# Linear attention stage: the batches interleaved, the sum of the keys from a ones column in the values, the quotient formed with features on the partitions

### What does this kernel compute?

```python
Q = relu(x @ Wq.T + bq) * decay      # decay over the position, 16 heads of 32
K = relu(x @ Wk.T + bk) * decay
V = x @ Wv.T + bv
KV = einsum('bhnd,bhne->bhde', K, V)
Ksum = K.sum(axis=2)
Z = 1.0 / (einsum('bhnd,bhd->bhn', Q, Ksum)[..., None] + 1e-6)
out = einsum('bhnd,bhde->bhne', Q, KV) * Z
return out.reshape(b, n, h * d) @ Wo.T + bo
```

### What does the change do?

The stage is written out flat, without loops, with all 16 token blocks resident and a ring of six banks. The values carry a column of ones behind every 128 features, so that the product of keys and values has the sum of the keys in its column 128. These sums are spread over the 32 columns of their head by the same mask as the key-value sums. With them as weights the denominators come out as [feature, token], 512 tokens wide, and so does the numerator; their quotient is what the output projection takes as weights. On TensorE the next batch's transposes stand between the key-value sums and the denominators, its keys and values between denominators and numerator, and its queries between numerator and output projection. VectorE takes the reciprocal of 128 x 512 denominators four times a batch, with the next batch's key additions in between. The first key projection waits for its own weights alone. Removed lines that the kernel above shows are cut.

```diff
@@ -1383,7 +1383,10 @@
 LIN_EPS = 1e-6
 
 
-def linear_attention(nc, x_in, wq, wk, wv, wo, bq, b_rows, decay_row, decay_col, same_head, own_head, ident, x_out):
+def linear_attention(nc, x_in, wq, wk, wv, wo, bq, b_rows, decay_row, decay_col, same_head, ident, x_out):
...
@@ -1391,49 +1394,47 @@
...
-        same, own = s.sb("same", [P, KD, P]), s.sb("own", [P, KD, HEADS])
-        ones, eps, pause = s.sb("ones", [P, HEADS]), s.sb("eps", [P, 1]), s.sb("pause", [P, 1])
+        same = s.sb("same", [P, KD, P])
+        eps, pause = s.sb("eps", [P, 1]), s.sb("pause", [P, 1])
         id_sb = s.sb("id", [P, P])
-        rows = [s.sb(f"rows{i}", [P, TB, D]) for i in range(2)]
+        x_tok = s.sb("x", [P, NT, D])
         xT = s.sb("xT", [P, KD, SEQ])
         qT, q_pos = s.sb("qT", [P, KD, SEQ]), s.sb("q_pos", [P, KD, SEQ])
-        k_pre, kd, v = s.sb("k_pre", [P, TB, D]), s.sb("kd", [P, TB, D]), s.sb("v", [P, TB, D])
-        kv, ksum = s.sb("kv", [P, KD, P]), s.sb("ksum", [P, KD, HEADS])
-        den, z = s.sb("den", [P, TB, HEADS]), s.sb("z", [P, TB, HEADS])
-        mix, mixT = s.sb("mix", [P, TB, D]), s.sb("mixT", [P, KD, SEQ])
-        stats, mv = s.sb("stats", [P, TB, 6]), s.sb("mv", [P, TB, 2])
-        std, rstd = s.sb("std", [P, TB]), s.sb("rstd", [P, TB])
-
-        ring = s.ps("ring", [P, 4, BANK])
-        small = s.ps("small", [P, 3, BANK])
-
...
-        x_loaded = [s.sem(f"x_in{i}") for i in range(2)]
+        k_pre, kd, v = s.sb("k_pre", [P, TB, D]), s.sb("kd", [P, TB, D]), s.sb("v", [P, TB, KD, P + 1])
+        kv, ksum = s.sb("kv", [P, KD, P]), s.sb("ksum", [P, KD, P])
+        z, mixT = s.sb("z", [P, KD, SEQ]), s.sb("mixT", [P, KD, SEQ])
+        stats, mv = s.sb("stats", [P, NT, 6]), s.sb("mv", [P, NT, 2])
+        std, rstd = s.sb("std", [P, NT]), s.sb("rstd", [P, NT])
+
+        BANKS = 6
+        ring = s.ps("ring", [P, BANKS, BANK])
+        small = s.ps("small", [P, 2, BANK])
...
 
...
-        uses = [(kind, i) for kind in ("xT", "k", "v", "q", "mix", "mixT", "out") for i in range(TB)]
-        PER, BANKS = len(uses), 4
...
+        project = lambda kind, b: [(kind, TB * b + i) for i in range(TB)] * (b < BATCH)
+        uses = project("xT", 0) + project("k", 0) + project("v", 0) + project("q", 0)
+        for b in range(BATCH):
+            uses += project("xT", b + 1) + project("den", b) + project("k", b + 1) + project("v", b + 1)
+            uses += project("num", b) + project("q", b + 1) + project("out", b)
+        place = {use: j for j, use in enumerate(uses)}
+        by_dve = [kind not in ("xT", "q") for kind, _ in uses]
+        taken_by = [sum(d == by_dve[j] for d in by_dve[:j + 1]) for j in range(len(uses))]
+
+        def taken(eng, kind, i):
+
+            j = place[kind, i]
+            eng.wait_ge(dve_took if by_dve[j] else act_took, taken_by[j])
+
+        def filled(eng, kind, i):
+
+            j = place[kind, i]
+            eng.wait_ge(full, j + 1)
             return ring[:, j % BANKS, :]
...
@@ -1441,189 +1442,209 @@
...
-            sp.dma_start(rows[0][:, :, :], x_in[0]).then_inc(x_loaded[0], 16)
-            for dst, src in ((wk_sb, wk), (wv_sb, wv), (wq_sb, wq), (wo_sb, wo), (same, same_head), (own, own_head)):
+            sp.dma_start(x_tok[:, 0:TB, :], x_in[0]).then_inc(x_loaded[0], 16)
+            sp.dma_start(wk_sb[:, :, :], wk).then_inc(k_in, 16)
+            sp.dma_start(bias[:, :, :], b_rows.partition_broadcast(P)).then_inc(w_in, 16)
+            for dst, src in ((wv_sb, wv), (wq_sb, wq), (same, same_head)):
                 sp.dma_start(dst[:, :, :], src).then_inc(w_in, 16)
             for dst, src in ((bq_sb, bq), (row, decay_row.partition_broadcast(P)), (col, decay_col)):
                 sp.dma_start(dst[:, :], src).then_inc(w_in, 16)
-            sp.dma_start(bias[:, :, :], b_rows.partition_broadcast(P)).then_inc(w_in, 16)
-            sp.dma_start(rows[1][:, :, :], x_in[1]).then_inc(x_loaded[1], 16)
-            with sp.Fori(0, BATCH // 2 - 1) as pair:
...
+            sp.dma_start(x_tok[:, TB:2 * TB, :], x_in[1]).then_inc(x_loaded[1], 16)
+            sp.dma_start(wo_sb[:, :, :], wo).then_inc(w_in, 16)
+            for b in range(2, BATCH):
+                sp.dma_start(x_tok[:, TB * b:TB * b + TB, :], x_in[b]).then_inc(x_loaded[b], 16)
+            for b in range(BATCH):
                 sp.wait_ge(norm_done, TB * b + TB)
-                sp.dma_start(x_out[b], rows[i][:, :, :]).then_inc(stored, 16)
+                sp.dma_start(x_out[b], x_tok[:, TB * b:TB * b + TB, :]).then_inc(stored, 16)
             sp.wait_ge(stored, 16 * BATCH)
...
         @block.tensor
         def _(pe):
             pe.wait_ge(id_in, 16)
-            pe.wait_ge(set_up, 2)
-            with pe.Fori(0, BATCH // 2) as pair:
...
+            def bank(kind, i):
+
+                j = place[kind, i]
+                if j >= BANKS:
+                    taken(pe, *uses[j - BANKS])
+                return ring[:, j % BANKS, :]
+
+            def turn(b):
+                if b < BATCH:
+                    pe.wait_ge(x_loaded[b], 16)
...
+                            mm = pe.transpose(out[:, k * P:(k + 1) * P], x_tok[:, t, k * P:(k + 1) * P], id_sb[:, :])
...
-                    for kind, w in (("k", wk_sb), ("v", wv_sb)):
...
+            def by_token(kind, b, w):
+                if b < BATCH:
+                    for t in range(TB):
+                        out = bank(kind, TB * b + t)
+                        taken(pe, "xT", TB * b + t)
+                        for k in range(KD):
+                            mm = pe.matmul(out, xT[:, k, t * P:(t + 1) * P], w[:, k, :], start=(k == 0), stop=(k == KD - 1))
+                        mm.then_inc(full, 1)
...
+            def queries(b):
+                if b < BATCH:
...
-                    taken(pe, b, at("v", TB - 1))
...
-                            pe.matmul(small[:, 0, m * P:(m + 1) * P], kd[:, t, m * P:(m + 1) * P], v[:, t, m * P:(m + 1) * P],
-                                      start=(t == 0), stop=(t == TB - 1))
-                    for m in range(KD):
-                        for t in range(TB):
-                            mm = pe.matmul(small[:, 1, m * HEADS:(m + 1) * HEADS], kd[:, t, m * P:(m + 1) * P], ones[:, :],
-                                           start=(t == 0), stop=(t == TB - 1))
...
+            def key_values(b):
+                pe.wait_ge(k_ready, TB * b + TB)
+                taken(pe, "v", TB * b + TB - 1)
+                for m in range(KD):
+                    at = m % 2 * (P + 1)
                     for t in range(TB):
...
+                        mm = pe.matmul(small[:, m // 2, at:at + P + 1], kd[:, t, m * P:(m + 1) * P], v[:, t, m, :],
+                                       start=(t == 0), stop=(t == TB - 1))
+                mm.then_inc(kv_full, 1)
+
+            def transposed(kind, b, w):
+                for m in range(KD):
+                    out = bank(kind, TB * b + m)
+                    mm = pe.matmul(out, w[:, m, :], q_pos[:, m, :], start=True, stop=True)
+                    mm.then_inc(full, 1)
+
+            turn(0)
+            pe.wait_ge(k_in, 16)
+            by_token("k", 0, wk_sb)
+            pe.wait_ge(w_in, 8 * 16)
+            by_token("v", 0, wv_sb)
+            queries(0)
+            for b in range(BATCH):
+                key_values(b)
+                turn(b + 1)
+                pe.wait_ge(kv_ready, 2 * b + 2)
+                pe.wait_ge(decayed, KD * b + KD)
+                transposed("den", b, ksum)
+                by_token("k", b + 1, wk_sb)
+                by_token("v", b + 1, wv_sb)
+                transposed("num", b, kv)
+                queries(b + 1)
+                for t in range(TB):
+                    out = bank("out", TB * b + t)
+                    if t == 0:
+                        taken(pe, "num", TB * b + TB - 1)
+                    for k in range(KD):
+                        mm = pe.matmul(out, mixT[:, k, t * P:(t + 1) * P], wo_sb[:, k, :], start=(k == 0), stop=(k == KD - 1))
+                    mm.then_inc(full, 1)
...
         def _(act):
-            act.wait_ge(w_in, 10 * 16)
             act.wait_ge(set_up, 2)
-            with act.Fori(0, BATCH // 2) as pair:
...
+            turned(0)
+            act.wait_ge(w_in, 8 * 16)
+            keys(0)
+            queries(0)
+            for b in range(BATCH):
+                turned(b + 1)
+                keys(b + 1)
+                queries(b + 1)
+                act.wait_ge(mv_ready, TB * b + TB)
+                act.activation(std[:, TB * b:TB * b + TB], mv[:, TB * b:TB * b + TB, 1], ACT.Sqrt, bias=eps[:, :]).then_inc(std_ready, 1)
...
         def _(pool):
-            pool.wait_ge(w_in, 10 * 16)
-            with pool.Fori(0, BATCH // 2) as pair:
...
+            pool.wait_ge(w_in, 8 * 16)
+            for b in range(BATCH):
+                for m in range(KD):
+                    taken(pool, "q", TB * b + m)
+                    if b:
```

(204 more changed lines are left out.)

9 lines of the change are left out of this document (removed).

### What did one profiled run look like?

How to read it: one execution, slowest core, us unless ns; L and a number is a source line. 1 busy time by engine, 2 the same in 40 slices (tenths; PEclk the granted TensorE clock), 3 DMA queues, 4 the chain that set the end, 5 groups by cost and what they waited for, 6 DMA issues and landing times. The chain is left out here.

```text
span 4896.9 us, 42306 instructions
## 1 busy us (share of the span) xinstructions
PE 4302.1 (88%) x15255; PEld 2193.5 (45%) x15255; DVE 2598.6 (53%) x3522; ACT 1567.1 (32%) x2879; POOL 1302.3 (27%) x674
## 2 busy tenths in 40 slices
PE   8888888898878999999999999995996898999555
PEld 3554544544533444444444444443563465444222
DVE  6977977977944444444454444442001112566655
ACT  4325325325313333333333333331221111455311
POOL 1542543533632322232223222220332010000000
PEclk9999999999999999999999999996998898899777
DMA  3001001001021111111111111006333201000200
GB/s 123 0 26 61 1 35 52 1 35 44 1 82 50 46 42 41 32 53 32 35 32 56 40 32 40 32 20 227 63 65 98 92 17 51 22 20 18 115 34 17
DMA packets 58752, 230.54 MB, mean 47 GB/s; under 512 B 8448, under 2 KB 10240, under 8 KB 46272
## 3 DMA queue, kind: packets, MB, share of 16 engines
q1 hardware_dynamic: 49824, 207.52, 11.9%
q0 software_dynamic: 8736, 20.45, 2.3%
HBM read 183.38 MB, written 44.56 MB: 47 GB/s over the span
## 5 line engine op out<-in xcount | busy, mean ns | idle before, releaser
L921 POOL TENSOR_TENSOR lat_prob<-lat_prob,lat_inv 128x1024 f32<-128x1024 f32 x256 | 479.5, 1895 | 1348.4 <-DVE lat_inv L957 1348.4
L398 POOL TENSOR_TENSOR ssm_w_in<-ssm_w_in,ssm_c_all 128x1024 f32<-128x1024 f32 x224 | 554.4, 2482 | 459.4 <-PE ssm_y L268 249.3
L268 PE MATMUL ssm_y<-ssm_w_in,ssm_id 128*128 128x512 f32 x1024 | 482.1, 598 | 11.6 <-DVE ssm_w_in L398 7.0
L258 PE MATMUL ssm_dbx<-ssm_diag,ssm_dtuT 128*128 128x256 f32 x1536 | 374.1, 387 | 113.6 <-DVE ssm_w_in L461 110.6
L461 DVE TENSOR_TENSOR_SCAN ssm_w_in<-ssm_work,ssm_dbx 128x512 f32<-128x512 f32 x384 | 442.6, 1200 | 49.7 <-ACT ssm_work L381 37.1
L770 PE MATMUL lat_proj<-lat_probT,lat_kv 128*128 128x512 f32 x1024 | 453.0, 595 | 0.0
L860 ACT ACTIVATE lat_prob<-lat_score,lat_nmax 128x1024 f32<-128x1024 f32 x256 | 285.4, 1115 | 449.4 <-DVE lat_nmax L952 449.3
L963 DVE COPY lat_probT<-lat_turned 128x512 f32<-128x512 f32 x256 | 176.7, 690 | 466.1 <-PE lat_turned L806 466.1
L381 ACT ACTIVATE ssm_work<-ssm_dt,ssm_a 128x512 f32<-128x512 f32 x512 | 331.1, 713 | 263.5 <-DVE ssm_w_in L461 263.5
L258 PEld LDWEIGHTS ssm_dbx<-ssm_diag,ssm_dtuT 128*128 128x128 f32 x1536 | 288.8, 191 | 254.5 <-DVE ssm_w_in L461 175.4
L952 DVE TENSOR_REDUCE lat_nmax<-lat_score 128x1 f32<-128x1024 f32 x256 | 301.3, 1219 | 137.5 <-PE lat_score L794 137.5
(11 more groups left out here) (313 smaller groups left out, 5796.8 us busy)
## 6 DMA issues: line engine op xcount, KB each, us to landing
lat_w_query<-in_lat_query SPq DMA_DIRECT2D x32, 512.0 KB, 3.2
lat_w_rank<-in_lat_rank SPq DMA_DIRECT2D x32, 448.0 KB, 3.3
ssm_c_all<-bc_rows SPq DMA_DIRECT2D x12, 1024.0 KB, 9.7
lat_w_wide<-in_lat_wide SPq DMA_DIRECT2D x32, 384.0 KB, 3.0
lat_fold_o<-folds SPq DMA_DIRECT2D x24, 512.0 KB, 3.6
moe_up_w<-in_moe_up SPq DMA_DIRECT2D x8, 1408.0 KB, 19.8
ssm_w_in<-in_ssm_in SPq DMA_DIRECT2D x5, 2048.0 KB, 9.0
rou_route<-in_route SPq DMA_DIRECT2D x8, 1024.0 KB, 14.4
```

The costliest lines, as they stand in the source:

```text
L258: mm = pe.matmul(dbx_ps[:, i % 2, t, :, :].rearrange("p n a -> p (n a)"), dtuT[:, n % 2, t, :], diag[:, t, DIAG.index(j), :, :].rearrange( ...
L268: mm = pe.matmul(y_ps[:, n % 2, :], id_sb[:, :], hc[g % 2][:, i, :], start=(j == 0 and i == 0), stop=(j == DUOS - 1 and i == 1))
L398: return eng.tensor_tensor(hc[g % 2], h[g % 2], c_all[:, 2 * j:2 * j + 2, :], ALU.mult)
L921: pool.tensor_tensor(prob[:, q % 2, h, :], prob[:, q % 2, h, :], inv[:, q, h:h + 1].broadcast_to([P, CTX]), ALU.mult).then_inc(scaled, 1)
```

### How long did it take before?

| | |
|---|---|
| time, median of 3 runs | 4897.79 us (4894.34 to 4902.02) |
| the profiled execution's own time | 4898.7 us |
| its span | 4896.9 us |
| PE busy | 4302.1 us (88%) |
| DVE busy | 2598.6 us (53%) |
| ACT busy | 1567.1 us (32%) |
| POOL busy | 1302.3 us (27%) |
| mean granted TensorE clock | 0.947 |

### What happened to the run time?

Change in run time: -0.95%.

| | before | after |
|---|---|---|
| median | 4896.77 us (4894.34 to 4902.02, 4 runs) | 4851.05 us (4848.81 to 4853.52, 4 runs) |
| span of the profiled execution | 4896.9 us | 4848.3 us |
| PE busy | 4302.1 us | 4257.0 us |
| DVE busy | 2598.6 us | 2656.0 us |
| mean granted TensorE clock | 0.947 | 0.952 |

The ratio is 0.9905, 95% interval 0.9892 to 0.9917: 45.7 us faster, where 40 were forecast. The stage, from its first transfer to the first of the next stage, went from 350.1 us (3799.53 to 4149.64) to 302.1 us (3794.37 to 4096.49), so 48.0 us less. The two profiles also differ outside it: the stages ahead ended 5.2 us earlier, and the stage behind took 456.3 us for 451.6. So the spans of the two profiles differ by 48.6 us, and the medians by 45.7.

What follows compares the result with a forecast made beforehand. TensorE's own work was taken to bound the kernel where the change acts. 46 us over four batches plus 10 at the start minus 16 in the last gave 40 us, so 4858 us, range 4846 to 4871.

Steps and rivals of the forecast that it cites:

- The work on TensorE: Each batch, key-value sums to output projection: 18.3 us of matmuls and transposes replaced by 6.9 us of products, giving back 11.4 us.
- Small waits and the slower clock after the last gap about cancel what the interleaved transposes save: TensorE across the batches: small waits and slower clock were taken to offset the transposes' saving, so no term entered the sum.
- The reciprocals hidden in three batches and exposed in the last: VectorE, 13.5 us a batch: covered by next batch's keys and values in three batches; in the last, 16 us go back.
- the way in which the time could have come out slower: VectorE's order exposes reciprocals in every batch: 64 us lost against 56 gained, about 4906 us; chance of slower 0.02.
- The start: First key projection needs only its own weights, estimated in by about 3810 instead of waiting to 3819.7: 10 us gained.

### Why was the prediction right, and where its terms were off?

**The main cause.** The kernel became 45.7 us faster (4896.77 to 4851.05 us) because TensorE, which sets the pace of this stage, has less to do in each batch and does not wait for the dearer quotient in three of the four. In place of 18.3 to 19.6 us a batch (sums of the keys, denominators, mix and transposes, with a wait of 0.9) stand eight products of 512 columns, which take 7.0 us. The time from the start of one batch's key-value sums to the next's fell from about 80 to 67.4 us, 38.5 us over three periods. The early start of the first key projection gave 13.2 us more, and the last batch lost 4.0. These sum to 47.7 of the 48.0 us by which the stage shrank. The new products alone give nothing: with the same products but the batches one after the other the kernel took 4900.12 us.

**The work on TensorE** was put at 11.4 us a batch, 18.3 us removed for 6.9 added, all of it taken for work. The new products took 7.0 us, as forecast. The 18.3 us were those of one batch; in the four batches they were 18.4, 19.6, 18.3 and 19.6. And about 5 us of them were clock. In the kernel before, the granted clock fell from 1.00 to 0.50 around the end of the first 16-column matmuls, stayed there through the 16-column denominators and came back only in the mix. With the 16-column matmuls of the kernel before made 128 wide, so that eight times as much is computed there, the denominators took 3.8 us for 7.0 and the kernel 4875.04 us for 4896.35: 21 us faster with nothing removed. So nearly half of what the new products gave in place of the old matmuls came from leaving the narrow form. The levels are those of the Trainium skill, "TensorE: Matmul & The Clock Gate", section "What's actually happening", where full clock is 2.4 GHz and the throttled state 1.2 GHz; in its words "the default state is throttled, and activity releases the throttle". The trace agrees on both levels: a 16-column instruction took about 0.22 us at 0.50 and 0.11 us at 1.00 (7.01 and 3.64 us for 32).

**Small waits and the slower clock after the last gap about cancel what the interleaved transposes save**: this step failed. They did not cancel. The periods fell by 12.7, 13.7 and 12.2 us and not by 11.4, which is 4.3 us more over three. About 3 us of these are the interleaving's: before, each key projection waited for the copies of the transposes just ahead of it (0.88, 1.11 and 0.88 us), and after it does not wait. Another 1.3 us is that the old matmuls took more than 18.3 us in two of these batches. The slower clock cost 1.75 us, in the last batch alone.

**The reciprocals hidden in three batches and exposed in the last**: right in mechanism and nearly in size. Four were put at 13.5 us and took 12.98; the output projection was to start 23 us after the key-value sums and started 21.7 us after (4050.81, the end of the sums, to 4072.47). The last batch was to lose 4.6 us net, 16 less 11.4, and lost 4.0. That this came so close is partly luck: the output projection started 1.3 us earlier than forecast and the matmuls removed there had taken 1.3 us more (19.6 us), against which the slower clock took 1.75 us. With all reciprocals left out, the last batch shortened by 13.4 us, the periods of the others did not change by more than 0.1 us, and the kernel took 4839.40 us. With the batches no longer woven, each batch waited 12.67 us and the kernel took 4900.12 us, 3.8 us above the kernel before (ratio 1.0012, interval 1.0002 to 1.0021). That was the way in which the time could have come out slower, forecast at 4906 us: the turned quotient with its wide reciprocals, the ones column and the early start together are worth nothing here without the weaving. What weaving would give the old by-token quotient was not tried. Nor was the ring of six banks tried alone: while the reciprocals run, VectorE takes a tile of keys every 3.80 us where TensorE fills one every 3.43, and TensorE's rows show no wait for it; whether a ring of four would, no run shows.

**The start** was put at 10 us and gave 13.2. The wait of 11.43 us ahead of the first keys went, of which 0.48 us came back ahead of the values: 11.0 us, since the weights of the keys landed at about 3802.1 (sent for at 3795.2, 6.9 us on the way), before the transposes had ended. The term left out that the first matmuls ran at half clock before; in the profiled run of the changed kernel the keys ran at full clock (13.90 us for 15.81), and this is most of the other 2.2 us. It is not the same in every execution: in the profiles of two other kernels with the same start the first keys took 14.97 and 15.11 us, and the start would have given 12.4 to 12.5 us. With the start alone undone the kernel took 4864.85 us, 13.8 more. That this agrees with 13.2 is in part chance, since its profile shows a start longer by 16.5 us, 3.3 of which come from a longer wait for all constants and a slower clock than in the kernel before.

**What stays open.** The stage became 48 us shorter, the median fell by 45.7. Why the granted clock falls around the 16-column matmuls and not around the 128-column ones is not shown either, only that it does. In six profiles the unchanged stage behind it took 451.6 to 456.3 us: 451.6 in the kernel before and 452.8 in it with wide matmuls, 453.6 to 456.3 in the four with the new stage. One profile of each cannot say whether the change gives a few microseconds back there, or whether it is chance.

### What carries over to other kernels?

Where TensorE sets the pace, an operand form that makes another engine's work far dearer (reciprocals of 13 us a batch in place of 0.55) can be had for nothing if enough of the next batch's matmuls stand between producer and consumer, as here; without them it cost 12.67 us of standstill a batch and the whole gain. Price the last batch by itself, since nothing stands behind it. And read the granted clock of short stretches, not only PE's busy share: here 16-column matmuls kept PE 100% busy at half clock, and making them 128 wide, with more computed, took 21 us off.

### What did the runs show of the hardware that was not expected?

- 32 instructions of 16 columns (16 matmuls), each with a weight load of 128x128, took 3.64 us at clock 1.00 and 7.01 us at 0.50; 32 of 128 columns took 3.74 to 3.84 us at 1.00. The weight loads were busy for 3.54 us of both the 3.64 and the 3.74. So 128 columns cost here next to nothing more than 16. The clock fell around the narrow ones in all four batches and around the 128-column ones in none, with the same 0.9 us gap between the two groups.
- The gap of 12.67 us ahead of the last output projection was followed by a clock of 0.52 over the next 3.5 us, which cost 1.75 us (15.65 for 13.90 us). In the kernel whose batches are not woven the projections behind four equal gaps took 15.57 to 16.39 us.
- VectorE's reciprocal of 128x512 took 3.34 us where an addition of the same size took 0.69. The Trainium skill, "VectorE: DVE Perf Modes", has the reciprocal as an iterative divide with a repeat count of 8 (section "First, the fixed hardware budget"). The trace shows it 4.8 times as dear as the addition.
